# A value projection's first groups in a hand-written order, and half of the tiles transposed by DMAs

**Trace summary.** One profiled execution on the slowest core, in us unless ns is written; L12 is line 12 of the kernel. 1 busy time (PEld: TensorE's weight loads), 2 busy tenths in 40 slices (PEclk: granted clock), 3 DMA queues, 4 the chain that ended last, 5 costly groups with the idle time before them and its releaser, 6 DMA issues.

```text
span 605.3 us, 7757 instructions; the slowest of 8 cores (603.5 to 605.3 us)
## 1 busy us (share of the span) xinstructions
PE 586.2 (97%) x2956; PEld 285.4 (47%) x3004; DVE 171.3 (28%) x314; ACT 144.3 (24%) x247; POOL 62.2 (10%) x56
## 2 busy tenths in 40 slices
PE   5799999999999999999999999999999999999997
PEld 4565456554444444444444444444444444444443
DVE  5477605543202120303021121303031211213043
ACT  2457643110141213030312112030302122120300
POOL 8001109960000000000000000000000000000000
PEclk8789999999999999999999999999999999999999
DMA  8990448109970000710900044072000000212033
GB/s 181 260 319 8 62 78 118 23 4 154 153 108 1 0 1 0 111 29 2 139 0 1 0 63 77 1 101 39 1 0 1 0 2 0 84 56 104 36 138 141
DMA packets 17827, 39.31 MB, mean 65 GB/s; under 512 B 1152, under 2 KB 1152, under 8 KB 17792
## 3 DMA queue, kind: packets, MB, share of 16 engines
q0 software_dynamic: 12752, 29.36, 27.3%
q1 hardware_dynamic: 5040, 9.46, 4.3%
HBM read 51.40 MB, written 8.39 MB: 99 GB/s over the span
## 4 chain that ended last, share of the span: by engine, by line
PE 95%; DMA 2%; issue 1%; DVE 1%; ACT 1%; DVEq 0%; ACTq 0%; POOL 0%; POOLq 0%
PE pb L309 36%; PE pb L291 36%; PE pb L233 9%; PE pb L272 9%; PE pb L254 2%; DMA win_sb<-wint 2%; PE pb L220 1%; ACT xn L416 1%; DVEq L344 0%; DVE st L343 0%; DVE xntm L361 0%; ACTq L411 0%; DVE acc L403 0%; POOL acc L151 0%; DVE nw L353 0%
## 5 line engine op out<-in xcount | busy, mean ns | idle before, releaser
L309 PE MATMUL pb<-w2p,hid 128*128 128x512 bf16 x1004 | 222.4, 379 | 1.0
L291 PE MATMUL pb<-xn,w1p 128*128 128x512 bf16 x1003 | 222.2, 379 | 1.1
L403 DVE TENSOR_TENSOR acc<-pb,acc 128x512 f32<-128x512 f32 x128 | 88.5, 691 | 353.5 <-PE pb L309 353.5
L461 ACT ACTIVATE hid<-pb,small_sb 128x512 bf16<-128x512 f32 x128 | 87.9, 687 | 354.8 <-PE pb L291 354.8
L309 PEld LDWEIGHTS pb<-w2p,hid 128*128 128x128 bf16 x1024 | 100.1, 98 | 120.9
L291 PEld LDWEIGHTS pb<-xn,w1p 128*128 128x128 bf16 x1024 | 100.0, 98 | 121.0
L233 PE MATMUL pb<-win_sb,xn 128*128 128x512 bf16 (+1 forms) x336 | 66.3, 358 | 7.4 <-ACT xn L416 4.8
L272 PE MATMUL pb<-wout_sb,att 128*128 128x512 bf16 x249 | 54.9, 379 | 0.4
L233 PEld LDWEIGHTS pb<-win_sb,xn 128*128 128x128 bf16 x336 | 34.2, 104 | 33.3 <-issue 8.1
L272 PEld LDWEIGHTS pb<-wout_sb,att 128*128 128x128 bf16 x256 | 24.9, 98 | 29.6
L201 POOL TENSOR_TENSOR acc<-acc,b_sb 128x1024 f32<-128x1024 f32 x16 | 36.9, 2342 | 0.0
(11 more groups left out here) (33 smaller groups left out, 89.1 us busy)
## 6 DMA issues: line engine op xcount, KB each, us to landing
w1p<-w POOLq DMA_DIRECT2D x4, 2048.0 KB, 17.4
w2p<-w POOLq DMA_DIRECT2D x4, 2048.0 KB, 18.1
out<-acc SPq DMA_DIRECT2D x32, 256.0 KB, 2.3
acc<-xp POOLq DMA_DIRECT2D x15, 512.0 KB, 24.0
win_sb<-wint POOLq DMA_DIRECT2D x4, 512.0 KB, 14.9
wout_sb<-woutt POOLq DMA_DIRECT2D x1, 2048.0 KB, 18.2
acc<-xp SPq DMA_DIRECT2D x1, 512.0 KB, 3.4
xh<-xp POOLq DMA_DIRECT2D x1, 512.0 KB, 34.1
```

The lines of the kernel that those rows point to most:

```text
L291: mm = pe.matmul(pb[4 + g1 % 4][:, :], w1p[p % 2][:, col:col + 128], xn[:, dc * TOK + c * 512:dc * TOK + (c + 1) * 512], start=(dc == 0), ...
L309: mm = pe.matmul(pb[g2 % 4][:, :], hid[i % 2][:, b * 512 + tt * 128:b * 512 + (tt + 1) * 128], w2p[p % 2][:, b * 1024 + gq * 512:b * 1024 ...
L403: v.tensor_tensor(dst, pb[g2 % 4][:, :], dst, op=ALU.add).then_inc(s_fin, 1)
L461: sc.activation(hid[i % 2][:, b * 512:(b + 1) * 512], pb[4 + g1 % 4][:, :], AF.Relu, bias=small_sb[:, blk:blk + 1]).then_inc(s_relu, 1)
```

**Starting point.**

| what | us |
|---|---|
| median of 3 executions (lowest, highest) | 607.59 (606.68, 608.36) |
| profiled execution, its own time | 606.83 |
| its span on the slowest core, core 4 (all cores) | 605.3 (603.5 to 605.3) |
| TensorE busy | 586.2 (97%) |
| VectorE busy | 171.3 (28%) |
| ScalarE busy | 144.3 (24%) |
| last tile load (`xh`) issued | 13.2 |
| first group of tile 4 starts on TensorE | 41.0 |
| first multiply of `attend` / of `project` | 90.4 / 97.4 |

**Computes.**

```python
# values x: 4 x 4096 x 1024; one layer
xn = layernorm(x)                                   # no scale, no shift
v = (xn @ input_weights.T), split in 8 heads of 128
probs[h, q, k] = exp(-0.5 * ((k - q - off[h]) / std[h])**2) / (std[h] * sqrt(2 pi))
att = einsum('hqk,bhkd->bhqd', probs, v) @ output_weight.T    # std 1, 2, 4, 8: a narrow band
ffn = relu(xn @ w1 + b1) @ w2 + b2                  # width 4096
out = x + att + ffn
```

**Change tried.** The loops over `TGROUP` and `RGROUP` give way to orders written out for TensorE and ScalarE, in which ScalarE takes a tile's deviation and copies it at other places between the groups' evictions. VectorE no longer takes the statistics of tile 5 before it normalises tile 4. Dummy multiplies by the identity (`warm`: 36, 14 and 14) stand before the first three value groups, beside the 44 that were there. Tiles 9 to 16 are transposed by DMAs issued from SyncE, from the normalised buffer straight into `xn`, once the last tile load has landed; TensorE's transposes and ScalarE's copies of these tiles go. The load of the output projection's weight waits until the last of these transposes has landed. `attend(2)` moves ahead of `project(0)`, and `attend(3)` ahead of `project(1)`.

```diff
+XT = 9
-TGROUP = [0, 1, 4, 9, 12, 14] + [16 + 2 * (t - 6) for t in range(6, NT)]
-RGROUP = [0, 0, 2, 5, 9, 12, 14] + [16 + 2 * (t - 7) for t in range(7, NT)]
...
+    s_xd = [sem(f"s_xd{t}") for t in range(XT, NT)]
...
@@ sync
             sync.dma_start(b2_sb[:, :], b2t[:, :]).then_inc(s_b2, 16)
+            sync.wait_ge(s_x[NT - 1], 16)
+            for t in range(XT, NT):
+                sync.wait_ge(s_xn, t + 1)
+                sync.dma_start_transpose(
+                    xn.rearrange("p (c n) -> p c n", c=8)[:, :, t * 128:(t + 1) * 128],
+                    xntm[t % 4][:, :]).then_inc(s_xd[t - XT], 16)
@@ gpsimd
+            g.wait_ge(s_xd[NT - 1 - XT], 16)
             g.dma_start(wout_sb.rearrange("p (c n) -> p c n", c=8),
                         woutt.rearrange("(c p) n -> p c n", p=128)).then_inc(s_wout, 16)
@@ tensor, values(i)
-                pe.wait_ge(s_xfm, t + 1)
+                if t < XT:
+                    pe.wait_ge(s_xfm, t + 1)
+                else:
+                    pe.wait_ge(s_xd[t - XT], 16)
@@ tensor
-            for _ in range(44):
-                pe.matmul(pb[5][:, 0:128], id_sb[:, :], id_sb[:, :], start=True, stop=True)
-            for i in range(len(VORDER)):
-                if i in TGROUP:
-                    transposes(TGROUP.index(i))
+            def warm(n):
+                for _ in range(n):
+                    pe.matmul(pb[5][:, 0:128], id_sb[:, :], id_sb[:, :], start=True, stop=True)
+            warm(44)
+            transposes(0)
+            warm(36)
+            values(0)
+            transposes(1)
+            warm(14)
+            values(1)
+            warm(14)
+            values(2)
+            transposes(2)
+            for i in range(3, 7):
                 values(i)
+            transposes(3)
+            for i in range(7, 11):
+                values(i)
+            transposes(4)
+            for i in range(11, 16):
+                values(i)
+            for t in range(4, NT):
+                values(2 * t + 8)
+                if t + 1 < XT:
+                    transposes(t + 1)
+                values(2 * t + 9)
             attend(0)
             attend(1)
+            attend(2)
             project(0)
-            attend(2)
+            attend(3)
             project(1)
-            attend(3)
@@ vector
-                if t >= 4:
+                if 4 <= t < XT + 4:
                     v.wait_ge(s_xt, t - 3)
+                elif t >= XT + 4:
+                    v.wait_ge(s_xd[t - 4 - XT], 16)
...
-            for t in range(4):
+            for t in range(6):
                 stats(t)
                 normalise(t)
-            stats(4)
-            for t in range(4, NT):
+            stats(6)
+            for t in range(6, NT):
@@ scalar
-            for i in range(len(VORDER)):
...
+            xn_out(0)
+            rstd(1)
+            value_out(0)
+            xn_out(1)
+            rstd(2)
+            value_out(1)
+            value_out(2)
+            xn_out(2)
+            value_out(3)
+            rstd(3)
+            for i in range(4, 7):
                 value_out(i)
+            xn_out(3)
+            for i in range(7, 10):
+                value_out(i)
+            rstd(4)
+            value_out(10)
+            xn_out(4)
+            for i in range(11, 15):
+                value_out(i)
+            rstd(5)
+            value_out(15)
+            for t in range(4, NT):
+                value_out(2 * t + 8)
+                if t == 5:
+                    rstd(6)
+                if 5 <= t < NT - 2:
+                    rstd(t + 2)
+                if t + 1 < XT:
+                    xn_out(t + 1)
+                value_out(2 * t + 9)
+                if 8 <= t < 12:
+                    kernel_row(t - 8)
```

More of the change, by code:

```diff
@@ L243, in attend @@
                     pe.wait_ge(s_prob, 4)
-                    pe.wait_ge(s_xfm, NT)
                 for h in range(NH):
@@ L392, in _ @@
             att_odd(1)
+            att_odd(2)
             residual(0)
-            att_odd(2)
+            att_odd(3)
             residual(1)
-            att_odd(3)
             residual(2)
@@ L442, in _ @@
             rstd(0)
-            for i in range(len(VORDER)):
[L444 to L450, removed]
-                value_out(i)
-                if 20 <= i < 28 and i % 2 == 0:
-                    kernel_row((i - 20) // 2)
+            xn_out(0)
[9 more added lines that the diff above has]
+            for i in range(4, 7):
+                value_out(i)
+            xn_out(3)
[19 more added lines that the diff above has]
+                    kernel_row(t - 8)
             for c in range(4):
```

**Estimate beforehand.** TensorE was taken to bound the kernel from 41.2 us on. Gains of 7.5 us before that point and 3.6 us behind it, summed to 11 us, less 1 us for a late first tile, gave 597.5 us, range 591 to 608.

**Outcome.** Run time went up by 1.8%.

The changed kernel takes 618.57 us (616.0 to 619.91) where the kernel before takes 607.76: the ratio is 1.0178, with a 95% interval of 1.016 to 1.0195. It is slower by 1.8%. The profiled execution took 616.0 us, with a span of 614.5 us on the slowest core, core 6, against 605.3 before: 9.2 us to be found.

The account below looks back on a forecast made before the run.

Parts of the forecast that it names:

- The change lets ScalarE start each tile's reciprocal deviation and copy earlier: Before 41.2 us: with dummy multiplies filling the waits, this was to return 7.5 of 10.7 us of TensorE's idle and slow time.
- The 7.5 us expected of the order: Before 41.2 us: 7.5 of 10.7 us (4.8 idle, 3.9 slow clock, some 2 first group and two transposes) come back.
- near 52: Value groups: TensorE would want tile 9 near 52 us and another tile each 3.45 us.
- The 3.6 us of the eight transposes: Behind 41 us: eight TensorE transposes of 0.45 us each leave, saving 3.6 us.
- its two gains: 7.5 us before 41.2 us and 3.6 us from the eight transposes behind it, summed to 11 us.
- 1 us for a late first tile: Taken off the summed gain of 11 us in case the first DMA-transposed tile comes late.
- The transfer's price: Tiles 9 to 16: a plain 256 KB transfer lands in 2.3 us, which would just serve; no row had a transposing one.
- The prediction's own strongest case against it: Transposing transfers take 6 us, tile 16 comes at 97 us not 76, project(0) starts near 116 not 97: 625 us; slower 0.17 overall.
- at about 4 us a tile the gain would just be spent: Tiles 9 to 16: transposing transfers of about 4 us each would just use up the gain.

**Why the prediction was wrong.**

The prediction said 597.5 us, 591 to 608, and faster with a chance of 0.76; the kernel took 618.57 and is slower by 1.8%. **The main cause is the place of the reciprocal deviations on ScalarE.** The new order takes those of tiles 4 to 16 later than before, from tile 5 on by three value groups or more. With these alone put back, and everything else of the change kept, the kernel took 600.67 us, a ratio of 0.9891 instead of 1.0178. With them late, TensorE waits 3.14 us before it can transpose tile 6, 3.6 us in all for the last eight tiles, and 5.65 us for the output projection's weight, whose load waits for the last of these.

**The step that failed: "The change lets ScalarE start each tile's reciprocal deviation and copy earlier".** For the deviations that holds at tiles 2 and 3 alone, and for the copies at tiles 2 to 4; from tile 5 on both stand three groups later or more. Before, tile 7's deviation stood ahead of the eviction of tile 4's first group; after, it stands behind that of tile 5's first. From tile 7 on a tile is then normalised only after TensorE has finished a group of the tile two before it (tile 6: of the tile just before it), so TensorE's own progress sets when its next input is made. For tile 16 it took 5.9 us from the end of that group to the transposed tile, while TensorE had 5.2 us of work. In the prediction the deviations were taken to be part of the gain without their positions being counted on both sides of the diff; counted, they would have shown this loop.

**The 7.5 us expected of the order**, of 10.7 us in which TensorE had idled or run slowly before tile 4, were there in part: tile 4 started 4.4 us earlier. By tile 9 the lead was 0.3 us, after the wait of 3.14 us for tile 6 to be normalised, and tile 9 started at 60.23 us where the prediction wanted it near 52. The order alone, with all transposes on TensorE, is 0.5% slower than the kernel before; with early deviations it is 0.8% faster, about 5 us.

**The 3.6 us of the eight transposes** that the DMAs take over did leave TensorE, but the last eight tiles took 3.99 us each instead of the 3.45 forecast, since TensorE waited five times for a DMA whose input was normalised late. With the deviations early TensorE ran 152 multiplies without a wait, and the three attention blocks ended 3.9 us earlier with the DMAs than without. Only some 2 us of this reached the time. On the slowest core most of it went into the load of the projection's weight, which waits for the last transpose and came 2.10 us late, and into the slow clock behind that wait; on two cores where the weight came in time the span was 3.8 and 4.0 us shorter than without the DMAs.

**The two parts do not add up.** Late deviations cost 1.3% with all transposes on TensorE (ratio 1.0052 against 0.9921) and 2.9% with the DMAs (1.0178 against 0.9891). So the DMAs, worth some 0.3% with early deviations, cost 1.3% with late ones: about half of the loss comes only where both are there, by the late tiles and the weight's load behind them. The prediction added its two gains, less 1 us for a late first tile, as if neither touched the other.

**The transfer's price.** The prediction had no row for a transposing transfer and took that of a store of 256 KB, 2.3 us; it takes 3.1 us from issue to landing. This was not the fault: that the DMAs would just serve was right, as the 152 multiplies without a wait show.

**The prediction's own strongest case against it**, 625 us, named the right place for a loss, a projection that starts late for want of its weight, but another cause. It put the late weight down to DMAs of 6 us. They take 3.1; their inputs came late, so that the last landed at 88.5 us, the weight at 108.0, and `project` started at 108.28 us instead of 97.37. That the third attention block, 3.5 us, now stands ahead of it covers only part of that. It also said that at about 4 us a tile the gain would just be spent; the tiles did come each 3.99 us, but from 60.23 us on and not from 52, and the kernel is 1.8% slower.

**Where the loss lies in the profiled execution:** 1.8 us at the end of the attention, 5.65 us of waiting for the weight and 2.0 us of slow clock behind it, together 9.5 against a difference of the spans of 9.2. The granted clock shows the last of these. In the windows view of the kernel after (stretch and its length in us; busy us and instructions of TensorE's multiplies, its weight loads, VectorE, ScalarE and GpSimd; granted clock, DMA share, GB/s)

```profile
105.00:110.00 5.00, 1.72 (x5) 0.66 (x6) 0.00 (x0) 0.00 (x0) 5.00 (x4) 0.56 1.10 171
```

the mean from 105 to 110 us is 0.56, and from 108.3 to 112 us, the projection's first multiplies after the 5.65 us of idling, it is 0.50: the lower of the clock's two levels, 1.2 of 2.4 GHz. The Trainium skill, "TensorE: Matmul & The Clock Gate", Part 1, says that an array that has idled goes to 1.2 GHz and is brought back by work; this trace agrees.

**The wait put ahead of the weight's load looked like the culprit in the trace and is not.** Without it the kernel took 625.17 us: the transposes that ran beside the load took up to 16.1 us instead of 3.1, and TensorE stood idle for 13.05 us in one piece. Of these two orders the change's is the better one; what was wrong is when the last transpose could begin. Whether a load ahead of all the transposes would be better still is not shown.

**What to carry to other kernels.**

When a loop that interleaves several engines is unrolled by hand, list for every small instruction that feeds a later stage the group it stood at before and after: a deviation, two instructions of 0.2 us, moved three groups or so down ScalarE's order from tile to tile, cost 17 to 18 us here, about half of it only together with the DMAs behind it. A wait that the trace names last is not always the one to take away: ask what its absence would set free, and follow the chain back to the first link that has moved. And where an eviction is named as releaser but belongs to a group finished long ago, look for the other semaphore of that wait, here a DMA's.

**What the runs showed of the hardware.**

A transposing DMA of one tile, 128x1024 bfloat16, mostly took 3.0 to 3.1 us from issue to landing, with a longest of 3.7 on the slowest core of the changed kernel and 4.6 on that of the run with early deviations, where they kept up with a tile each 3.45 us. Packets under 512 bytes rose from 1,152 to 9,600, that is 1,056 a tile.

Beside a load of 2 MB that GpSimd issues, two of these DMAs took 16.1 and 12.5 us on the slowest core, while the load took 18.0, no longer than the 18.2 of the kernel before. The Trainium skill, "DMA: Bandwidth & Descriptors", Queues, rings and completion order, says that each DMA engine takes turns between its queues packet by packet. That would let many small packets fall behind a few large ones; the times agree with it, but no run here separated the size of the packets from other causes.

The same wait of 1.96 to 1.97 us for tile 4 stands on all eight cores of the changed kernel, but what followed differs: the next 48 multiplies took 7.92 us on three cores and 6.26 on the other five. On the slowest core, one of the three, the granted clock was 0.52 from 32 to 34 us.
